# Expert rows added in DRAM by accumulating scatters, in place of two planes added in SBUF

## The chip, the cores and the metric

The kernel is one program on one core of a Trainium2 chip. The metric is device time in microseconds; before the change the median of 3 runs is 6052.65 (6050.11 to 6054.22). Engines are named as in the profile: PE (TensorE), DVE (VectorE), ACT (ScalarE), POOL (GpSimd) and SP (SyncE).

## What is computed

Two layers over x of shape (128, 128, 128), in fp32. Each layer is x = x + gnn(layernorm(x)), then x = x + ffn(layernorm(x)). Only the end of the last one, a mixture of experts, is touched:

```python
def _L1_ffn_ref(x, Wr, W1s, b1s, W2s, b2s, W1p, b1p, W2p, b2p):
    gelu = lambda t: jax.nn.gelu(t, approximate=False)
    shared = gelu(x @ W1s + b1s) @ W2s + b2s
    rw = jax.nn.softmax(x @ Wr, axis=-1)
    topw, topi = jax.lax.top_k(rw, K)                     # K = 2 of E = 8
    topw = topw / jnp.sum(topw, axis=-1, keepdims=True)
    mask = jnp.sum(jax.nn.one_hot(topi, E, dtype=topw.dtype) * topw[..., None], axis=-2)
    h = gelu(jnp.einsum('bsd,edf->bsef', x, W1p) + b1p)
    priv = jnp.einsum('bsef,efd->bsed', h, W2p) + b2p
    return shared + jnp.einsum('bsed,bse->bsd', priv, mask)
x = x + _L1_ffn_ref(_layernorm(x, axis=-1), ...)
```

There are M = 16384 tokens (128 blocks of 128), each a row of 128 floats (512 bytes). Every token goes to exactly two of the eight private experts.

## The kernel before

X, all 8.4 MB of the residual, stays in SBUF for the whole run, one token per partition and block. The work is in stages. First comes layer 0's attention, beside a sort of the 524288 edges (until about 1490 us). Then the main loop (about 1510 to 5400 us) runs over 32 chunks of four blocks in a software pipeline (G, D, E, F, H): graph aggregation, attention, feed-forward, and for H the shared expert and the router. In it DVE adds the shared expert's result to X (step "shared", L1778), ACT stores the normalised rows to xrows (L869) and the routing data, called meta, behind them (L855), and SP loads them back 28 blocks later into xstage (load_rows, L487), from where POOL scatters each row to its two expert regions in xslot (L612). Rows of xslot are 132 floats: x, the first of its two slots, the token's number, and the two weights. Regions are padded to full tiles with rows copied from the first blocks of xrows (L526).

The expert loop (about 5420 to 5970 us) runs over NT = 72 tiles of T = 512 slots, in pairs (h = 0, 1) with two buffers for everything. SP loads the next tile (load_tile, L534) and the expert's weights (L539). PE multiplies (L1297 up, L1304 down) with the gelus on ACT between them (L900). DVE works out from the slot whether this is the token's first or second expert (L1845), the row to write to (dest, L1846: the token's number, in plane 0 or plane 1 of yrows) and the weight, and multiplies PE's result by it into yst (L1855, which also empties PSUM). POOL then scatters four times 128 rows of yst to yrows (L641) and waits until they have landed before it frees the tile's buffers:

```python
pool.wait_ge(y_scattered[h], 64 * u + 64)                # L645
pool.sem_inc(y_freed, 1)                                 # L646
```

DVE waits for y_freed of two tiles back before it writes dest and yst again (vec.wait_ge(y_freed, t + 1)); PE waits for yst of two tiles back before it overwrites its bank of PSUM.

The tail: SP loads both planes of yrows, eight blocks at a time, into three buffers (L561, 32 loads of 512 KB). DVE adds each pair to X (L1863, L1864), and ACT stores X to the output (L907, 16 stores of 512 KB).

Queues matter in this order. On SP the scatter's landings are awaited before the first load of the tail. On ACT the store of xrows is followed by the copy of xT3 and then by the normalisation n1 (L776), which waits for DVE's norm1. At the start of the main loop SP stores 28 dummy blocks (L491), waits for them, then issues the first load_rows.

Of the kernel before, what the change touches and what calls it, by code (L numbers as in the profile page):

```python
# [9 lines left out]
F32 = mybir.dt.float32  # L10
# [4 lines left out]
P = 128  # L15
Q = 4
T = Q * P
# [19 lines left out]
LAG = 28  # L37
ROW = P + 4
NB8 = 8
# [14 lines left out]
class Chain:  # L54
# [12 lines left out]
    def wait(self, eng):  # L67
        eng.wait_ge(self.sem, self.i * self.per + self.n)
# [14 lines left out]
def program(nc, a, NB, NE):  # L83
# [32 lines left out]
    yrows = nc.dram_tensor("yrows", (2 * M, P), F32, kind="Internal").ap()  # L116

    with ExitStack() as ctx:
        def sb(name, shape, dt=F32):
            return ctx.enter_context(nc.sbuf_tensor(name, shape, dt))  # L120
# [4 lines left out]
        def sem(name):  # L125
            return ctx.enter_context(nc.semaphore(name))
# [23 lines left out]
        for name, shape in (  # L150
# [10 lines left out]
            if w[name] is None:  # L161
# [117 lines left out]
        in_tile = sb("in_tile", [P, Q])  # L279
        ringf = ring[:, :, :, :].rearrange("p a k w -> p (a k w)")  # L280
# [5 lines left out]
        ybuf = [t[:, lo:lo + 2 * NB8 * P].rearrange("p (o b f) -> p o b f", o=2, b=NB8)  # L286
                for t, lo in ((spare[0], 2 * T), (spare[1], 0), (spare[1], 2 * NB8 * P))]
# [82 lines left out]
        rows_in = [sem(f"rows_in{k}") for k in range(3)]  # L370
        y_freed = sem("y_freed")
        rows_added = sem("rows_added")
        gate_ready = sem("gate_ready")
        chain3 = sem("chain3")
        final_chain = sem("final_chain")
# [61 lines left out]
        def _(sp):  # L437
            def wait(sm_, value):
                sp.wait_ge(sm_, value)
                sp.sem_inc(passed, 1)  # L440
# [53 lines left out]
            wait(dummies_out, 16 * LAG)  # L494
            for stored in (xrow_out, meta_out):
                sp.sem_inc(stored, 16 * (LAG // Q))
# [59 lines left out]

            for k in range(NB // NB8):
                if k >= 3:
                    sp.wait_ge(rows_added, k - 2)
                for o in range(2):  # L560
                    sp.dma_start(ybuf[k % 3][:, o, :, :], yrows.rearrange("(o b n) f -> n o b f", o=2, n=P)[:, o, k * NB8:(k + 1) * NB8, :]).then_inc(rows_in[k % 3], 16)  # L561
            sp.wait_ge(result_out, 16 * (NB // NB8))

# [3 lines left out]
        def _(pool):  # L567
# [66 lines left out]

            pool.sem_inc(y_freed, 2)
            with pool.Fori(0, NT // 2) as u:
                for h in range(2):
                    pool.wait_ge(V3S.sem, V3S.at(u * 2 + h, "y"))
                    pool.sem_inc(passed, 1)
                    for q in range(Q):  # L640
                        pool.indirect_dma_start(  # L641
                            out=yrows, out_offset=bass.IndirectOffsetOnAxis(ap=dest[h][:, q:q + 1], axis=0),
                            in_=yst[h][:, q, :], in_offset=None, bounds_check=2 * M - 1, oob_is_err=False,
                        ).then_inc(y_scattered[h], 16)
                    pool.wait_ge(y_scattered[h], 64 * u + 64)  # L645
                    pool.sem_inc(y_freed, 1)  # L646
# [3 lines left out]
        def _(act):  # L650
# [3 lines left out]
            def copy(steps, i, name, dst, src, *waits):  # L654
                for st, what in waits:
                    act.wait_ge(st.sem, st.at(i, what))
                act.activation(dst, src, ACT.Copy).then_inc(steps.sem, 1)  # L657
# [121 lines left out]
            def iteration(i, G, D, E, F, H):  # L779
# [87 lines left out]
                if F:  # L867
                    act.wait_ge(AF.sem, AF.at(f_, "xr"))
                    act.dma_start(by_block[:, bass.ds(f_ * Q + LAG, Q), 0:P], xr.rearrange("p (q f) -> p q f", q=Q)).then_inc(xrow_out, 16)  # L869
                    copy(AF, f_, "xT3", xTb[:, :], pB0[:, :], (TF, "xT3"))  # L870
                if E:
                    act.wait_ge(VE.sem, VE.at(e, "norm1"))
                    normalised(AE2, e, "n1", a1, lambda q: a1[:, q * P:(q + 1) * P], 3)
# [30 lines left out]

            for k in range(NB // NB8):
                act.wait_ge(rows_added, k + 1)
                act.dma_start(a["out"].rearrange("b n f -> n b f")[:, k * NB8:(k + 1) * NB8, :],  # L907
                              X[:, k * NB8:(k + 1) * NB8, :]).then_inc(result_out, 16)
# [401 lines left out]
        def _(vec):  # L1310
# [8 lines left out]
            def do(chain, ins, bare=False):  # L1319

                chain.count(ins)
                chain.wait(vec)
                if bare:
                    vec.sem_inc(passed, 1)
# [255 lines left out]
            vec.wait_ge(TE.sem, TE.at(NCH - 1, f"down{E0 - 1}"))  # L1580
            do(cm, vec.tensor_tensor(dn, dn, gmall[:, :].unsqueeze(1).broadcast_to([P, NB, H0]), ALU.add))
# [5 lines left out]
            do(cm, vec.tensor_scalar(meta[:, :, 1], in_tile[:, :], float(M - T), None, op0=ALU.add))  # L1587
# [250 lines left out]
            with vec.Fori(0, NT // 2) as u:  # L1838
                c3.turn(u)
                for h in range(2):  # L1840
# [5 lines left out]
                    c3.count(vec.scalar_tensor_tensor(dest[h], is0, float(-M), col(1), ALU.mult, ALU.add))  # L1846
# [11 lines left out]

            xs = Chain(final_chain, 0)
            for k in range(NB // NB8):  # L1860
                vec.wait_ge(rows_in[k % 3], 32 * (k // 3 + 1))
                xk = X[:, k * NB8:(k + 1) * NB8, :]
                do(xs, vec.tensor_tensor(xk, xk, ybuf[k % 3][:, 0, :, :], ALU.add))  # L1863
                vec.tensor_tensor(xk, xk, ybuf[k % 3][:, 1, :, :], ALU.add).then_inc(rows_added, 1)  # L1864
# [50 lines left out]
```

## Time and profile before

| | |
|---|---|
| median of 3 runs | 6052.65 us |
| profiled execution | 6054.6 us, its span 6052.8 us |
| PE busy | 4329.8 us (72%) |
| DVE busy | 3566.7 us (59%) |
| POOL busy | 2963.7 us (49%) |
| ACT busy | 2464.5 us (41%) |
| DMA | 320.38 MB, mean 53 GB/s |

Busy time is what an engine spends in instructions; a stage's limit shows only in that stage, and the shares over the whole span mix several. The span is that of the profiled execution, which took 1.95 us more than the median of the runs.

### The profile page before, as it was taken

The numbers are of one execution on the slowest core, as the hardware profiler recorded it, in microseconds if no ns is written. First come the engines' busy times: TensorE is split into PE (matmuls) and PEld (weight loads), VectorE is DVE, ScalarE is ACT, GpSimd is POOL, SyncE is SP. The second block draws the span as 40 slices with busy tenths as digits, with TensorE's granted clock in tenths as the row PEclk, the third lists the DMA queues.
The fourth block names the chain that finished last, engine by engine and source line by source line (L and its number), as shares of the span: only waits on it lengthen the run. The fifth ranks groups of instructions, "written<-read, shape, count | busy, mean of one in ns | idle before, by whom it ended". The sixth has DMA issues, their size and how long they took to land.

```text
span 6052.8 us, 110721 instructions
## 1 busy us (share of the span) xinstructions
PE 4329.8 (72%) x28637; PEld 3093.4 (51%) x28701; DVE 3566.7 (59%) x10076; ACT 2464.5 (41%) x4956; POOL 2963.7 (49%) x2950
## 2 busy tenths in 40 slices
PE   2777687774256777777777777777777777759994
PEld 1555455553134555555555555555555555537773
DVE  8888888875245565566566556556656556631223
ACT  1545555552023344344434334434434433434441
POOL 0000000000777777777767766776776676225552
PEclk8888888877566777677667767767767767879997
DMA  3110000004222223232223222222222222124447
GB/s 105 35 35 28 34 28 34 28 34 80 30 41 35 35 42 41 39 48 41 38 37 46 39 36 45 40 36 44 39 37 40 41 39 35 34 58 141 139 139 220
DMA packets 511025, 320.38 MB, mean 53 GB/s; under 512 B 210094, under 2 KB 445662, under 8 KB 510222
## 3 DMA queue, kind: packets, MB, share of 16 engines
q0 software_dynamic: 93568, 67.73, 11.6%
q1 hardware_dynamic: 316542, 188.72, 11.3%
q10 hardware_dynamic: 100624, 60.96, 3.8%
q14 instruction: 220, 1.80, 0.1%
q8 instruction: 71, 1.16, 0.1%
HBM read 189.64 MB, written 101.00 MB: 48 GB/s over the span
## 4 chain that ended last, share of the span: by engine, by line
PE 39%; DVE 30%; issue 12%; ACT 9%; POOL 4%; DVEq 4%; DMA 2%; SPq 1%; ACTq 0%; POOLq 0%
PE pS L1102 4%; PE p L1304 4%; DVE spare L1345 4%; PE p L1114 3%; POOL spare L626 3%; PE pS L946 3%; ACT big L800 2%; PE psG L1297 2%; PE pS L1297 2%; PE p L958 2%; PE p L1074 2%; DVE X L1750 2%; PE psG L1046 2%; DVE nb_ L1376 1%; DVE nb_ L1375 1%
## 5 line engine op out<-in xcount | busy, mean ns | idle before, releaser
L626 POOL DMA_INDIRECT spare<-node_rows,gidx x2322 | 2333.5, 1005 | 773.2 <-issue 694.3
L1345 DVE TENSOR_TENSOR spare<-spare 128x2048 f32<-128x2048 f32 (+1 forms) x442 | 748.9, 1744 | 34.1 <-ACT spare L665 27.2
L601 POOL PARTITION_ALL_REDUCE gmall<-gmx x1 | 2.3, 2313 | 1413.0 <-DVE gmx L1522 1413.0
L1074 PE MATMUL p<-dm,words 128*128 (+1 forms) x6912 | 242.3, 168 | 561.2 <-ACT words L657 561.2
L657 ACT ACTIVATE words<-psG 128x1024 bf16<-128x1024 bf16 x256 | 262.1, 1024 | 633.8 <-PE psG L1046 626.5
L1074 PEld LDWEIGHTS p<-dm,words 128*128 128x128 bf16 x6912 | 214.8, 101 | 590.5 <-issue 342.5
L1603 DVE SCALAR_TENSOR_TENSOR Og<-ring_dst,pair_base,iota 128x1152 bf16 (+1 forms) x258 | 366.3, 1420 | 203.1 <-SPq L507 165.6
L1659 DVE TENSOR_TENSOR pairw<-ring,p 128x72 f32<-128x72 f32 x256 | 59.7, 233 | 659.5 <-PE p L1074 340.1
L1114 PEld LDWEIGHTS p<-vext,spare 128*128 128x128 f32 x2048 | 398.6, 296 | 52.6 <-issue 45.5
L641 POOL DMA_INDIRECT yrows<-big,small x288 | 283.4, 984 | 280.2 <-DVE sm L1849 207.8
L1114 PE MATMUL p<-vext,spare 128*128 128x17 f32 x2048 | 401.3, 345 | 9.0 <-DVE bufC L1691 5.4
L612 POOL DMA_INDIRECT xslot<-ones_zero x258 | 280.2, 1086 | 246.2 <-DMA ones_zero<-xrows 173.2
L657 ACT ACTIVATE spare<-p 128x512 f32<-128x512 f32 x256 | 149.5, 596 | 599.6 <-PE p L1109 597.0
L1046 PE MATMUL psG<-identb,Og 128*128 128x128 bf16 x2056 | 255.7, 276 | 118.9 <-DVE Og L1603 64.7
L1685 DVE TENSOR_REDUCE nmax<-pS 128x8 f32<-128x1024 f32 x128 | 156.7, 1224 | 306.6 <-PE pS L1102 302.9
L800 ACT ACTIVATE big<-pS,nmax 128x128 f32<-128x128 f32 x1024 | 277.7, 383 | 144.7 <-DVE nmax L1685 144.7
L1060 PE MATMUL psG<-spare,Og 128*128 x2304 | 243.8, 202 | 55.9 <-DVE spare L1665 42.8
L1855 DVE TENSOR_TENSOR big<-p,small 128x512 f32<-128x512 f32 x72 | 49.8, 692 | 387.1 <-PE p L1304 387.1
L946 PE MATMUL pS<-xTb,big 128*128 128x512 f32 x512 | 271.1, 657 | 0.0
L1304 PE MATMUL p<-spare,hid 128*128 128x128 f32 x2304 | 269.0, 275 | 0.0
L1304 PEld LDWEIGHTS p<-spare,hid 128*128 128x128 f32 x2304 | 262.9, 192 | 0.0
L958 PE MATMUL p<-big,hid 128*128 128x128 f32 x2048 | 262.7, 281 | 0.0
(412 smaller groups left out, 9467.0 us busy)
## 6 DMA issues: line engine op xcount, KB each, us to landing
spare<-in_m_W SPq DMA_DIRECT2D x148, 256.0 KB, 2.9
spare<-node_rows,gidx POOLq DMA_INDIRECT x2322
expert_rows<-yb SPq DMA_DIRECT2D x32, 1024.0 KB, 4.3
yb<-expert_rows ACTq DMA_DIRECT2D x32, 1024.0 KB
ring<-spare SPq DMA_DIRECT2D x258, 126.0 KB
ring<-xslot SPq DMA_DIRECT2D x74, 264.0 KB, 3.2
spare<-yrows SPq DMA_DIRECT2D x32, 512.0 KB, 8.8
ones_zero<-xrows SPq DMA_DIRECT2D x130, 67.0 KB
```

The source lines that it names most:

```text
L626: pool.indirect_dma_start(out=stage[:, h, 0, k, :], out_offset=None, in_=node_rows, in_offset=bass.IndirectOffsetOnAxis(ap=gidx[:, h, 0, k ...
L641: pool.indirect_dma_start(out=yrows, out_offset=bass.IndirectOffsetOnAxis(ap=dest[h][:, q:q + 1], axis=0), in_=yst[h][:, q, :], in_offset= ...
L657: act.activation(dst, src, ACT.Copy).then_inc(steps.sem, 1)
L800: m = act.activation(pexp[:, k, :], pS[:, k, :], ACT.Exp, bias=nmax[:, q, k:k + 1])
L946: pe.matmul(pS[:, 4 * f:4 * f + 4, :], w["f_W1"][:, e, f, :], xTb[:, :], start=True, stop=True).then_inc(TE.sem, 1)
L958: m = pe.matmul(p7[:, q * P:(q + 1) * P], hid[:, f, q * P:(q + 1) * P], w["f_W2"][:, e, f, :], start=False, stop=(f == 1), skip_group_chec ...
L1046: m = pe.transpose(OTp[:, k * P:(k + 1) * P], og(g)[:, k, :], identb[:, :])
L1074: m = pe.matmul(d8[:, k * 8:(k + 1) * 8], OT[:, k, :], dm3[:, bass.ds(block, 1), part, :].rearrange("p o f -> p (o f)"), start=(part == 0) ...
L1114: m = pe.matmul(ctxp[:, head * (HD + 1):(head + 1) * (HD + 1)], PTs[:, head, :], vext[:, q, head, :], start=True, stop=True)
L1304: m = pe.matmul(out[:, q * P:(q + 1) * P], hid1[:, f, q * P:(q + 1) * P], tile_W2[h][:, f, :], start=(f == 0 and q == 0), stop=(f == FC - ...
L1345: m = vec.tensor_tensor(y[o], x[0], x[1], op)
L1603: return vec.scalar_tensor_tensor(Og[:, bass.ds(g % OGS, 1), :, :].rearrange("p o k e -> p (o k) e"), dst, pair_base[:, bass.ds(g >> 1, 1) ...
```

## The change

The second plane of yrows goes; it has M rows for the tokens and T rows for padding. In the main loop ACT stores each chunk of X to yrows as soon as the shared expert is in it, so that yrows holds X before the expert loop. POOL waits for these stores ahead of the expert loop, and its scatters add to the rows in DRAM (compute_op=ALU.add) where before they wrote rows of their own. The token's row is its number alone. Padding rows were marked out of bounds and skipped; they now carry the number of one of the T spare rows, from a small tile, dump, which DVE makes and SP stores over two columns of the first blocks of xrows. In the tail SP copies yrows to the output, DRAM to DRAM, in 8 pieces of 16 blocks; the loads, DVE's additions and ACT's stores go.

```diff
-NB8 = 8
+NB8 = 16
-    yrows = nc.dram_tensor("yrows", (2 * M, P), F32, kind="Internal").ap()
+    yrows = nc.dram_tensor("yrows", (M + T, P), F32, kind="Internal").ap()
@@ SP, before the main loop
             wait(dummies_out, 16 * LAG)
+            sp.wait_ge(tables_ready, 1)
+            sp.dma_start(xrows.rearrange("b p w -> p b w")[:, 0:Q, P + 1:P + 3], dump[:, :, :]).then_inc(dummies_out, 16)
+            wait(dummies_out, 16 * LAG + 16)
@@ SP, the tail
             for k in range(NB // NB8):
-                if k >= 3:
-                    sp.wait_ge(rows_added, k - 2)
-                for o in range(2):
-                    sp.dma_start(ybuf[k % 3][:, o, :, :], yrows.rearrange("(o b n) f -> n o b f", o=2, n=P)[:, o, k * NB8:(k + 1) * NB8, :]).then_inc(rows_in[k % 3], 16)
+                sp.dma_start(a["out"][k * NB8:(k + 1) * NB8, :, :], yrows[k * NB8 * P:(k + 1) * NB8 * P, :].rearrange("(b n) f -> b n f", n=P)).then_inc(result_out, 16)
             sp.wait_ge(result_out, 16 * (NB // NB8))
@@ POOL, the expert loop
+            pool.wait_ge(shared_out, 16 * NCH)
             pool.sem_inc(y_freed, 2)
...
                             out=yrows, out_offset=bass.IndirectOffsetOnAxis(ap=dest[h][:, q:q + 1], axis=0),
-                            in_=yst[h][:, q, :], in_offset=None, bounds_check=2 * M - 1, oob_is_err=False,
+                            in_=yst[h][:, q, :], in_offset=None, bounds_check=M + T - 1, compute_op=ALU.add,
@@ ACT, the main loop
                     copy(AF, f_, "xT3", xTb[:, :], pB0[:, :], (TF, "xT3"))
+                if H:
+                    act.wait_ge(VH.sem, VH.at(h, "shared"))
+                    act.dma_start(yrows[0:M, :].rearrange("(b n) f -> n b f", n=P)[:, bass.ds(h * Q, Q), :], X[:, bass.ds(h * Q, Q), :]).then_inc(shared_out, 16)
@@ ACT, the tail
-            for k in range(NB // NB8):
-                act.wait_ge(rows_added, k + 1)
-                act.dma_start(a["out"].rearrange("b n f -> n b f")[:, k * NB8:(k + 1) * NB8, :],
-                              X[:, k * NB8:(k + 1) * NB8, :]).then_inc(result_out, 16)
@@ DVE
+            do(cm, vec.tensor_scalar(dump[:, :, :], in_tile[:, :].unsqueeze(2).broadcast_to([P, Q, 2]), float(M), None, op0=ALU.add))
...
-            do(cm, vec.tensor_scalar(meta[:, :, 1], in_tile[:, :], float(M - T), None, op0=ALU.add))
+            do(cm, vec.tensor_scalar(meta[:, :, 1], in_tile[:, :], float(-T), None, op0=ALU.add))
...
-                    c3.count(vec.scalar_tensor_tensor(dest[h], is0, float(-M), col(1), ALU.mult, ALU.add))
+                    c3.count(vec.tensor_copy(dest[h], col(1)))
...
-            for k in range(NB // NB8):
-                vec.wait_ge(rows_in[k % 3], 32 * (k // 3 + 1))
-                xk = X[:, k * NB8:(k + 1) * NB8, :]
-                do(xs, vec.tensor_tensor(xk, xk, ybuf[k % 3][:, 0, :, :], ALU.add))
-                vec.tensor_tensor(xk, xk, ybuf[k % 3][:, 1, :, :], ALU.add).then_inc(rows_added, 1)
```

## Rows read from the trace of the kernel before

**Rows 1.** The page, 40 slices of the span: POOL's busy tenths and the DMA rate.

```profile
POOL 0000000000777777777767766776776676225552
...
GB/s 105 35 35 28 34 28 34 28 34 80 30 41 35 35 42 41 39 48 41 38 37 46 39 36 45 40 36 44 39 37 40 41 39 35 34 58 141 139 139 220
```

**Rows 2.** Stretches of the span: expert loop; copy of pads; stores of sorted keys; tail.

```profile
core 0: us, PE busy (x) PEld busy (x) DVE busy (x) ACT busy (x) POOL busy (x), PEclk, DMA share, GB/s
...
5600.00:5800.00 200.00, 200.00 (x1187) 147.56 (x1186) 40.67 (x186) 87.19 (x135) 106.29 (x108) 1.00 0.47 141
...
5401.00:5417.00 16.00, 0.00 (x0) 0.00 (x0) 0.00 (x0) 0.00 (x0) 4.20 (x5) 0.50 0.90 156
1450.00:1463.00 13.00, 4.20 (x20) 2.69 (x20) 8.39 (x15) 2.63 (x7) 0.00 (x0) 0.64 1.01 383
...
5973.00:6050.00 77.00, 0.00 (x0) 0.00 (x0) 39.20 (x32) 0.00 (x0) 0.00 (x0) 0.50 1.11 319
```

**Rows 3.** Timeline of the expert loop: start, duration, engine, line, [idle before <-releaser].

```profile
5862.72 0.98 POOL L641 DMA_INDIRECT yrows<-big,small  x1 [2.40 <-DVE sm L1849]
...
5866.58 0.98 POOL L641 DMA_INDIRECT yrows<-big,small  x1 [0.30 <-issue]
...
5866.83 0.69 DVE L1855 TENSOR_TENSOR big<-p,small 128x512 f32<-128x512 f32 x1 [4.00 <-PE p L1304]
...
5869.07 0.22 DVE L1845 SCALAR_TENSOR_TENSOR sm<-in_tile,pair_base,ring 128x4 f32<-128x4 f32 x1 [1.55 <-POOLq L646]
...
5870.20 0.98 POOL L641 DMA_INDIRECT yrows<-big,small  x1 [2.64 <-DVE sm L1849]
...
5874.28 0.69 DVE L1855 TENSOR_TENSOR big<-p,small 128x512 f32<-128x512 f32 x1 [4.14 <-PE p L1304]
...
5877.44 0.98 POOL L641 DMA_INDIRECT yrows<-big,small  x1 [2.38 <-DVE sm L1849]
```

**Rows 4.** Timeline of POOL: the two scatters with a long idle time before them.

```profile
5648.28 0.98 POOL L641 DMA_INDIRECT yrows<-big,small  x1 [2.25 <-issue]
...
5856.76 0.98 POOL L641 DMA_INDIRECT yrows<-big,small  x1 [2.25 <-issue]
```

**Rows 5.** Groups of the expert loop: line, count, busy us, mean ns, idle before by releaser.

```profile
L641 POOL DMA_INDIRECT yrows<-big,small x288 | 283.4, 984 | 280.2 <-DVE sm L1849 207.8 <-issue 70.2 <-DVE big L1855 2.2
...
L1845 DVE SCALAR_TENSOR_TENSOR sm<-in_tile,pair_base,ring 128x4 f32<-128x4 f32 x70 | 15.5, 222 | 30.8 <-POOLq L646 30.6
```

**Rows 6.** Timeline of POOL and SP where the loop ends and the tail begins.

```profile
5969.08 0.98 POOL L641 DMA_INDIRECT yrows<-big,small  x1 [0.30 <-issue]
5971.26 1.01 SPq L561 DMA_DIRECT2D spare<-yrows  x2
```

**Rows 7.** DMA issues of the span: count, KB each, median us from issue to landing.

```profile
xrows<-spare ACTq DMA_DIRECT2D x32, 256.0 KB, 3.5
```

**Rows 8.** A gather and the SP issue behind it; durations (ns min/median/max) of indirect DMAs.

```profile
2515.79 0.95 POOL L626 DMA_INDIRECT spare<-node_rows,gidx  x1 [0.30 <-issue]
...
2519.20 0.51 SPq L504 DMA_DIRECT2D ring<-spare  x1
...
L626 POOL DMA_INDIRECT spare<-node_rows,gidx x2322: 940/947/2432, 1511.0 to 5125.0; - x194
...
L612 POOL DMA_INDIRECT xslot<-spare x56: 982/985/1807, 5150.1 to 5405.4; - x56
```

**Rows 9.** Timeline of ACT in the main loop around the place of the new store.

```profile
3565.23 0.60 ACT L657 ACTIVATE xTb<-p 128x512 f32<-128x512 f32 x1
3572.39 1.65 ACT L776 ACTIVATE bufD<-bufD,nbias,rs 128x128 f32<-128x128 f32 x4 [6.56 <-DVE nbias L1393]
```

**Rows 10.** Timeline of SP and POOL where the main loop begins.

```profile
1511.41 0.33 SPq L487 DMA_DIRECT2D ones_zero<-xrows  x1
...
1522.57 1.03 POOL L612 DMA_INDIRECT xslot<-ones_zero  x1 [0.30 <-issue]
```

More of the change, by code:

```diff
@@ L279, in program @@
         in_tile = sb("in_tile", [P, Q])
+        dump = sb("dump", [P, Q, 2])
         ringf = ring[:, :, :, :].rearrange("p a k w -> p (a k w)")
@@ L285, in program @@
         basef = pair_base[:, 0:NTAB]
-        ybuf = [t[:, lo:lo + 2 * NB8 * P].rearrange("p (o b f) -> p o b f", o=2, b=NB8)
-                for t, lo in ((spare[0], 2 * T), (spare[1], 0), (spare[1], 2 * NB8 * P))]
         XB = 8 * Q
@@ L369, in program @@
         w_in = [sem("w_in0"), sem("w_in1")]
-        rows_in = [sem(f"rows_in{k}") for k in range(3)]
         y_freed = sem("y_freed")
-        rows_added = sem("rows_added")
+        shared_out = sem("shared_out")
         gate_ready = sem("gate_ready")
         chain3 = sem("chain3")
-        final_chain = sem("final_chain")
         VA1 = Steps(sem("vector_a1"), ["penalty", "max", "prob"], first=0)
@@ L1857, in _ @@
                 c3.end()
-            xs = Chain(final_chain, 0)
-            for k in range(NB // NB8):
-                vec.wait_ge(rows_in[k % 3], 32 * (k // 3 + 1))
-                xk = X[:, k * NB8:(k + 1) * NB8, :]
-                do(xs, vec.tensor_tensor(xk, xk, ybuf[k % 3][:, 0, :, :], ALU.add))
-                vec.tensor_tensor(xk, xk, ybuf[k % 3][:, 1, :, :], ALU.add).then_inc(rows_added, 1)
 _OUT = ((128, 128, 128), "float32")
```

## The prediction

> **What bounds the kernel now.** I read the page's 40 slices first, then the table by stretches, then the groups of the expert loop, then that loop's timeline on POOL, DVE and SP, and last the ends of the chain of waits. The slices show where the change works: the last five or so, where POOL issues the expert scatters, and the last half slice, where only DMA moves [rows 1]. The table by stretches shows three regimes [rows 2]. In the expert loop TensorE is busy for all 200 us of a 200 us stretch at the full granted clock (1.00, the 2.4 GHz level), with DMA at 0.47. In the tail it is idle, and the DMA engines are full (1.11) at 319 GB/s. So the loop is bound by TensorE and the tail by DMA.
>
> The timeline of the loop tells how safe the first of these is. TensorE's beat shows in VectorE's evacuation (L1855), which follows each tile's last matmul: 5866.83 and 5874.28, so 7.45 us a tile [rows 3]. POOL's own cycle is a serial string: four scatters 1.29 apart, the last ending 4.85 us after the first began, then the wait until all have landed (L645), then y_freed, then the next tile. In this stretch POOL was behind, so its starts show the cycle that POOL alone would run: 5862.72, 5870.20, 5877.44, which is 7.48 and 7.24, mean 7.36 [rows 3]. POOL is therefore only 0.09 us a tile faster than TensorE. It was behind because it stopped twice for 1.95 us longer than usual (2.25 instead of 0.30) [rows 4], and regained this at about 0.1 us a tile; while it does, VectorE's next tile waits for y_freed (L1845 behind L646, 30.8 us of idle in the loop), which costs nothing as long as TensorE has its two tiles of lead [rows 3, 5]. This is the place where the change decides.
>
> **Part 1, the tail (gain).** Removed: 32 loads of 512 KB, 32 adds on VectorE, 16 stores of 512 KB, in all 25.2 MB through the DMA engines. The tail runs from SP's first load at 5971.26 to the span's end 6052.8: 81.5 us [rows 6]. Added: 8 copies of 1 MB from DRAM to DRAM, 8.39 MB, contiguous on both sides, issued by SP with no wait between them. Neither the size nor the form is in the trace. One bound is the stretch of the two 2 MB stores of sorted keys, long rows, 383 GB/s: 21.9 us. The other is the DRAM to DRAM copy of the pads in rows of 528 bytes, 156 GB/s: 53.8 us [rows 2]. The new copy has long runs like the first, so I take 25 us, near that end. To this comes what a transfer costs beyond its bytes: a 256 KB store lands 3.5 us after its issue [rows 7], of which 0.8 us are bytes at 319 GB/s, so 2.7 us. Tail after: 28 us, **saving 53.5 us**, bounds 57 and 25.
>
> **Part 2, the scatters (loss).** The same 288 scatters, now with an add in flight. Per tile two things can grow: the time from the last issue to its landing (call it L), and the duration of each of four issues (d each). No accumulating DMA is in the trace.
> - L. Landing is bounded by zero and by what a transfer that must read DRAM takes longer than one that reads SBUF. A scatter of before: the last one ends at 5969.08 + 0.98 = 5970.06, and SP, which waits for its landing, issues at 5971.26, 1.20 us later [rows 6]. A gather from node_rows: it ends at 2515.79 + 0.95 = 2516.74, and SP, waiting for it, issues at 2519.20, 2.46 us later [rows 8]. So L lies between 0 and 1.26 us. No gain is possible, since the write remains and a read is added. Reading SBUF and DRAM side by side, on DMA engines that are at 0.47 in the loop [rows 2], should cost less than the whole of that, so I take 0.5 us.
> - d. Gathers of 112 bytes a row take 947 ns (median), scatters of 528 bytes 985 ns, those of 512 bytes 984 ns [rows 8, 5]. Width thus costs next to nothing; but all three name each row once for reading and once for writing, and here a row has to be read from two places. Bounds: 0 (as those three forms hardly differ) and 0.98 us (twice the work). The rows lie at the low end, so I take 0.15 us, four times 0.6 us.
> - Together x = 1.1 us a tile. POOL's cycle becomes 7.36 + 1.1 = 8.46 us, 1.01 us over TensorE's 7.45. There are 72 tiles, 71 steps between them: 71 x 1.01 = 72 us, plus 1.1 us for the last tile. The two stops of 1.95 us are no longer regained: 4 us. **Loss 77 us**. Who is late: DVE waits for y_freed two tiles back, TensorE for yst two tiles back, and both fall in step with POOL.
>
> One rule speaks against the change. The trace shows one read per row and has none with two. The Trainium skill, page "Collectives: The Full Stack", section "The bandwidth ceiling: the fold count and why AG ≠ RS ≠ AR", says that an add done on the DMA path posts two read descriptors for each chunk on the same ring, and that the reads, not the adding, halve the rate; by that the time of the data alone would double in L, and the generator has twice the read entries to write, which is the second rival below.
>
> **Part 3, the rest.** ACT issues 32 stores of X (256 KB each) in the main loop, right behind the copy of xT3. The wait for "shared" is over by then, as TensorE makes xT3 only after it. Behind it stands the normalisation n1, before which ACT sits idle 6.56 us for VectorE [rows 9]; an issue of 0.4 us goes into that gap, and if the gap went, 32 x 0.4 = 13 us would show. The bytes, 8.4 MB at 319 GB/s, are 26 us of DMA time over 3.9 ms; they can delay gathers, at worst all of it, at best none: I take 2 us. POOL waits for shared_out ahead of its expert loop, where it would stand idle for TensorE's whole first tile anyway, at least one beat of 7.45 us [rows 3], against 3.5 us for such a store to land [rows 7]. The dump rows add one VectorE instruction, a wait of SP on tables_ready (which VectorE gives before SP is there) and one small DMA before load_rows(0). Behind it on SP waits the first xstage, issued at 1511.41; POOL wants it at 1522.57 [rows 10]. A small store takes some 3.5 us by [rows 7], so 4 us of a slack of some 8 go: nothing. Without that cover it would cost the 4 us once. The copy that replaces the arithmetic of dest (L1846) costs the same, 0.17 us, beside TensorE. The padding rows, formerly skipped, are now written; they belong to the same 288 issues.
>
> **Sum.** 77 + 2 - 53.5 = +25.5 us. On the profiled execution, span 6052.8: 6078. That execution took 6054.6, 1.8 more than its span and 2.0 more than the median 6052.65, so on the scale of the medians also about **6078 us**. As a formula: net = 72x - 54, zero at x = 0.75 us, the edges of 0.2% (12 us, about what a measurement can tell from no change) at 0.58 and 0.92.
>
> **The rivals.**
> - *POOL's growth is small, the tail wins* (not slower). If d is 0 and L 0.4, x = 0.4 and net is -25: 6028 us; if POOL stays under TensorE's beat altogether, 5996 to 6001. For: three forms of indirect DMA of different width have the same duration [rows 5, 8]. Against: it needs x under 0.58, of which the reading of DRAM alone may take up to 1.26. It decides from x = 0.75. The Trainium skill, page "DMA: Bandwidth & Descriptors", section "Anatomy of one DMA — SWDGE (gpsimd) path", says that many descriptors can be emitted before their extra cost shows; by that rule d is 0 and this rival is the outcome. Chance 0.33.
> - *The second read entry lengthens each issue* by a half to the whole of 0.98 us: with L 0.5, x = 2.46 to 4.42, net +123 to +264: 6176 to 6317 us. For: POOL's 0.98 us must be spent on something, and rows are what it lists. Against: the same rows as above. Chance 0.11.
> - *The copy doesn't bring what it should*: DRAM on both sides keeps it at the pads' 156 GB/s, the saving is 25, and with x = 1.1 the net is +54: 6107 us. For: the only DRAM to DRAM rows of the trace. Against: their 528 byte pieces. Chance 0.08.
>
> **How the numbers follow.** Forecast (x from 0.92 to 2.2, tail as above: +12 to +104 us, 6065 to 6157): 0.35. Between the edges (x 0.58 to 0.92, within 12 us of before): 0.13. So faster 0.33, same 0.13, slower 0.35 + 0.11 + 0.08 = 0.54. Cases of both signs are large, so the range spans them: below 6010 would need x under about 0.15 (0.08), above 6200 x over 2.7 (0.10). Range 6010 to 6200; the likeliest case's own is 6065 to 6157.
>
> **What would show it.** In the profile of after: TensorE's share in the loop under 1 and the distance between evacuations at 8.4 us rather than 7.45; VectorE's waits for y_freed in every tile, where they were 30.8 us in all [rows 5]; the mean of POOL's scatter (984 ns before) gives d, and the time from its last end to the next L1845 gives L; no VectorE work in the tail and about 28 us from SP's first copy to the end. ACT's idle before n1 should shrink by 0.4 us. Wrong is the prediction if the beat stays at 7.45, or if the tail is over 40 us.

## The result, and the profile after

| | before | after |
|---|---|---|
| median | 6051.48 us (4 runs, 6050.11 to 6054.22) | 6201.34 us (4 runs, 6191.68 to 6209.16) |
| ratio to before | | 1.0246 (95%: 1.023 to 1.0263) |
| profiled execution, its span | 6054.6, 6052.8 us | 6197.62, 6195.8 us |
| first scatter to yrows starts | 5436.53 | 5436.94 |
| last scatter to yrows starts | 5969.08 | 6164.69 |

The change costs 150 us; the forecast was +25.5, and the range ended 1.3 us below the median. The four scatter starts of the table split the difference of the two spans, 143.0 us, without a rest: 0.4 us up to the first scatter, 195.2 us more from the first to the last (727.75 against 532.55), and 52.6 us less from the last to the end (31.11 against 83.72).

The page of the kernel after, from its parts 2, 3 and 5 (the two lines of 40 slices answer to [rows 1], the groups to [rows 5]):

```profile
POOL 0000000002777777777676776776676672256665
...
GB/s 104 33 34 35 28 33 28 35 31 81 34 32 35 44 41 41 50 43 39 47 42 37 47 42 37 47 42 37 47 42 38 47 42 32 49 109 103 102 105 132
...
q0 software_dynamic: 125824, 69.82, 13.5%
...
HBM read 181.25 MB, written 109.39 MB: 47 GB/s over the span
...
L638 POOL DMA_INDIRECT yrows<-big,small x288 | 447.9, 1555 | 309.4 <-DVE sm L1845 240.0
...
L1841 DVE SCALAR_TENSOR_TENSOR sm<-in_tile,pair_base,ring 128x4 f32<-128x4 f32 x72 | 16.2, 225 | 593.0 <-POOLq L643 571.0
```

The scatter's mean is 1555 ns, where it was 984. VectorE's first instruction of a tile (L1845 before, L1841 here) waits for y_freed 571 us in all, where it was 30.6 [rows 5]: 8.2 us in each of 70 tiles (the first two find it set). Over the last slices DMA moves 102 to 109 GB/s, where it was 139 to 141 [rows 1]: the same work spread over more time.

The table by stretches, of the expert loop and of the tail; it answers to [rows 2]:

```profile
5600.00:5800.00 200.00, 165.38 (x866) 121.51 (x865) 30.96 (x139) 65.68 (x99) 123.90 (x80) 0.91 0.54 105
6170.00:6195.00 25.00, 0.00 (x0) 0.00 (x0) 0.00 (x0) 0.00 (x0) 0.00 (x0) 0.50 0.91 304
```

TensorE was busy for 200 us of 200 in the loop and now is for 165, and the mean of its granted clock is 0.91, where it was 1.00. In the tail no engine works and the copies move 304 GB/s. The timeline of POOL, VectorE and TensorE in that loop, which answers to [rows 3], and of the place where the tail begins ([rows 6]):

```profile
5701.75 1.55 POOL L638 DMA_INDIRECT yrows<-big,small  x1 [3.06 <-DVE sm L1845]
5703.60 1.55 POOL L638 DMA_INDIRECT yrows<-big,small  x1 [0.30 <-issue]
5705.47 1.55 POOL L638 DMA_INDIRECT yrows<-big,small  x1 [0.30 <-issue]
5707.32 1.55 POOL L638 DMA_INDIRECT yrows<-big,small  x1 [0.30 <-issue]
5711.78 1.55 POOL L638 DMA_INDIRECT yrows<-big,small  x1 [2.90 <-DVE sm L1845]
...
5701.78 0.69 DVE L1851 TENSOR_TENSOR big<-p,small 128x512 f32<-128x512 f32 x1
...
5710.81 0.23 DVE L1841 SCALAR_TENSOR_TENSOR sm<-in_tile,pair_base,ring 128x4 f32<-128x4 f32 x1 [8.34 <-POOLq L643]
...
5712.00 0.69 DVE L1851 TENSOR_TENSOR big<-p,small 128x512 f32<-128x512 f32 x1
...
5705.62 5.37 PE L1299 MATMUL p<-spare,hid 128*128 128x128 f32 x32
...
5715.95 3.74 PE L1299 MATMUL p<-spare,hid 128*128 128x128 f32 x32
...
6164.69 1.55 POOL L638 DMA_INDIRECT yrows<-big,small  x1 [0.30 <-issue]
6168.02 5.08 SPq L558 DMA_DIRECT2D out_x<-yrows  x8
```

POOL's cycle is in these lines. Four issues start 1.86 apart (1.55 and 0.30 between), so the string of four takes 5707.32 + 1.55 - 5701.75 = 7.12 us, where it took 4.85. Then the landing: VectorE, released by y_freed, starts 5710.81 - 5708.87 = 1.94 after the last issue's end, where that was 1.51 (5869.07 less 5866.58 + 0.98, [rows 3]). The next tile's first issue starts 0.97 after VectorE did (5711.78). The timeline names VectorE's L1845 as what ended POOL's idle time. By the code, though, POOL waits only for the evacuation (L1851) of its own tile, and that was made a cycle earlier, at 5701.78. So this 0.97 is no wait for VectorE.

VectorE's evacuation at 5712.00 follows the moment it may: TensorE had its result ready at 5710.99. That holds although TensorE's clock falls in part of the tiles. The 32 products L1299 that take 5.37 us ran at a mean granted clock of 0.68 (5705.6 to 5711.0), with 0.50, the 1.2 GHz level, from 5707 to 5709 while TensorE was busy throughout; those of the next tile take 3.74 us at 1.00. TensorE had been idle for 2.07 us until 5705.12, just ahead of the slow ones, and for 1.04 us ahead of the others. In the loop this costs nothing that shows: VectorE's evacuation waits for TensorE in five tiles only, 19.0 us in all, 17.8 of them in the first three.

Over the whole loop the cycle is (727.75 - 3 x 1.86) / 71 = 10.17 us a tile, where POOL's own was 7.36.

### The profile page after: what moved, and what is told of

Its sections match the earlier page's. It is cut to its first block, busy times and chain, and to the rows that moved or that the text cites. A ratio compares the mean times of both kernels' runs of the same rounds, so it can differ in the third digit from the quotient of the medians.

```text
span 6195.8 us, 110803 instructions
## 1 busy us (share of the span) xinstructions
PE 4386.6 (71%) x28700; PEld 3120.0 (50%) x28701; DVE 3529.4 (57%) x10045; ACT 2471.5 (40%) x4956; POOL 3109.1 (50%) x2950
## 3 DMA queue, kind: packets, MB, share of 16 engines
q0 software_dynamic: 125824, 69.82, 13.5%
HBM read 181.25 MB, written 109.39 MB: 47 GB/s over the span
## 4 chain that ended last, share of the span: by engine, by line
DVE 28%; PE 27%; issue 16%; POOL 11%; ACT 8%; DMA 5%; DVEq 4%; SPq 1%; POOLq 0%; ACTq 0%
POOL spare L622 6%; POOL yrows L638 4%; PE pS L1097 4%; DVE spare L1340 4%; DMA yrows<-big,small 4%; PE p L1109 3%; PE pS L941 3%; PE p L953 2%; ACT big L797 2%; PE p L1069 2%; DVE X L1746 2%; PE psG L1041 1%; DVE nb_ L1371 1%; DVE nb_ L1370 1%; DVEq L1646 1%
## 5 line engine op out<-in xcount | busy, mean ns | idle before, releaser
L638 POOL DMA_INDIRECT yrows<-big,small x288 | 447.9, 1555 | 309.4 <-DVE sm L1845 240.0
L1841 DVE SCALAR_TENSOR_TENSOR sm<-in_tile,pair_base,ring 128x4 f32<-128x4 f32 x72 | 16.2, 225 | 593.0 <-POOLq L643 571.0
L1299 PE MATMUL p<-spare,hid 128*128 128x128 f32 x2304 | 298.7, 293 | 0.0
L1299 PEld LDWEIGHTS p<-spare,hid 128*128 128x128 f32 x2304 | 293.8, 210 | 0.0
```

Of the source, the lines that this page charges most:

```text
L638: pool.indirect_dma_start(out=yrows, out_offset=bass.IndirectOffsetOnAxis(ap=dest[h][:, q:q + 1], axis=0), in_=yst[h][:, q, :], in_offset= ...
L1299: m = pe.matmul(out[:, q * P:(q + 1) * P], hid1[:, f, q * P:(q + 1) * P], tile_W2[h][:, f, :], start=(f == 0 and q == 0), stop=(f == FC - ...
```

## The experiments

Three theories went in. A: the price of the change lies in the adding form of the scatter, part in its issue on POOL, part in its landing, and it shows in full because POOL waits for the landing in every tile. B: it lies elsewhere, in the padding rows now written, in the stores of X, in the waits moved, or in rows that each cost more because they are read from two places. C: the slower landing alone is the price, and the issue costs nothing. The kernel before was run beside each, and "ratio" is against it on that chip (medians 6041.99 beside e1 to e4, 6049.49 beside e5 to e8, 6042.2 beside e9 and e10, 6045.99 beside e11). "Loop" is from the first scatter's start to the last one's.

**e1_noadd.** The kernel after with plain scatters; the addition of the experts' rows is left out, all else stands.

```diff
-                            in_=yst[h][:, q, :], in_offset=None, bounds_check=M + T - 1, compute_op=ALU.add,
+                            in_=yst[h][:, q, :], in_offset=None, bounds_check=M + T - 1,
```

> The changed kernel with its 288 scatters writing instead of adding, and nothing else altered (the output leaves the additions out). If the added read and its issue are the whole loss (theory A), POOL's scatter is back at about 984 ns, the expert loop at TensorE's 7.45 us a tile, and the time is the kernel before less the shorter tail: 6052 - 53 = about 6000 us. If instead the stores of X in the main loop, the dump rows or the landing of the padding rows cost something (theory B), it stays above 6020 us.

6006.54 us, ratio 0.9942 (0.9925 to 0.9958). The loop takes 537.34 us; its stretch and its scatters:

```profile
5600.00:5800.00 200.00, 200.00 (x1187) 147.56 (x1186) 40.56 (x186) 87.22 (x135) 106.04 (x108) 1.00 0.46 142
...
L638 POOL DMA_INDIRECT yrows<-big,small x288 | 282.7, 982 | 283.9 <-DVE sm L1845 211.2
```

So the adding form is nearly the whole loss: the loop of after is 190.4 us longer than this one, of the 191.4 us between the two spans. The tail (28.2 us from the first copy to the end) is a gain of its own. Theory B keeps a small part. The loop is 4.8 us longer than in the kernel before, because POOL falls behind at its end (TensorE's last evacuation is at 5963.65, and was at 5963.63). And by the medians e1 gains 35 us on the kernel before (25 to 45), where the two traces give 48.4. The rest, 3 to 23 us, stands in no trace: the first scatter starts at 5436.58, and started at 5436.53, but the profiled execution of before took 6054.6 us, where its medians beside the experiments are 6042 to 6049. What costs this rest, the stores of X for instance, stays open.

**e2_add_first and e3_add_last.** One adding scatter per tile of four, the first or the last; the others write plainly, so three quarters of the additions are left out.

```diff
+                        adds = dict(compute_op=ALU.add) if q in (0,) else {}      # e3: (3,)
-                            in_=yst[h][:, q, :], in_offset=None, bounds_check=M + T - 1, compute_op=ALU.add,
+                            in_=yst[h][:, q, :], in_offset=None, bounds_check=M + T - 1, **adds,
```

> The changed kernel with the add on the first of a tile's four scatters only; the other three write (the output leaves out their additions). Theory A, issue and landing are two separate prices on one serial string: the first scatter's issue is longer by 0.57 us, its landing is over long before the fourth's, so POOL's cycle is 7.36 + 0.57 = 7.93 us and the time is the one without adds plus 72 x (0.57 - 0.09) + 4 = about +38 us, near 6040. Theory C, what counts is the slower landing alone (or the DMA engines being kept busy): no longer cycle, within 10 us of the kernel without adds.

> The same with the add on the fourth scatter only (the output leaves out the others' additions). Theory A: issue 0.57 and landing 0.5 us both lie on POOL's string, cycle 8.43 us, time over the kernel without adds 72 x (1.07 - 0.09) + 4 = about +75 us, near 6075; the difference to the run with the add on the first scatter, about 35 us, is the landing by itself. Theory C: all of it is landing, so the time is over 6100 though only one scatter in four adds.

e2: 6054.53 us, ratio 1.002 (1.001 to 1.0029), loop 589.63. e3: 6078.87 us, ratio 1.0058 (1.0041 to 1.0075), loop 608.37. Over e1 that is 48 us (38 expected) and 72 us (75 expected). The timeline of POOL in one tile of e2 and in one of e3, each with the start of the next:

```profile
5699.63 1.58 POOL L639 DMA_INDIRECT yrows<-big,small  x1 [2.41 <-DVE sm L1846]
5701.52 1.03 POOL L639 DMA_INDIRECT yrows<-big,small  x1 [0.30 <-issue]
5702.85 1.00 POOL L639 DMA_INDIRECT yrows<-big,small  x1 [0.30 <-issue]
5704.15 0.98 POOL L639 DMA_INDIRECT yrows<-big,small  x1 [0.30 <-issue]
5708.10 1.58 POOL L639 DMA_INDIRECT yrows<-big,small  x1 [2.96 <-DVE sm L1846]
```

```profile
5711.68 1.03 POOL L639 DMA_INDIRECT yrows<-big,small  x1 [3.07 <-DVE sm L1846]
5713.01 1.00 POOL L639 DMA_INDIRECT yrows<-big,small  x1 [0.30 <-issue]
5714.32 0.98 POOL L639 DMA_INDIRECT yrows<-big,small  x1 [0.30 <-issue]
5715.60 1.58 POOL L639 DMA_INDIRECT yrows<-big,small  x1 [0.30 <-issue]
5720.01 1.02 POOL L639 DMA_INDIRECT yrows<-big,small  x1 [2.83 <-DVE sm L1846]
```

An adding issue takes 1.58, and the two plain ones behind it 1.03 and 1.00 (in e3 they belong to the next tile): the string grows by 0.65 in both. POOL waits for all four landings, and what decides is the one that comes last. So the place matters: the idle time ahead of a tile is 2.83 to 3.07 with the adding one last, against 2.41 and 2.96 in turn with it first and 2.40 to 2.64 in the kernel before [rows 3]. In the loop e3 is 18.7 us longer than e2 (24 by the medians, where about 35 was expected), so an adding scatter that isn't last still delays the landing of the plain ones behind it somewhat. That is theory A in both its halves, issue and landing. Theory C had e2 within 10 us of e1 and e3 above 6100, and is refuted by both.

**e5_rows_add and e6_rows_plain.** Scatters of 128, 96, 64 and 32 rows in place of four times 128, adding and plain; the rest of the rows is left out.

```diff
-                    for q in range(Q):
+                    for q, n in enumerate((128, 96, 64, 32)):
-                            out=yrows, out_offset=bass.IndirectOffsetOnAxis(ap=dest[h][:, q:q + 1], axis=0),
-                            in_=yst[h][:, q, :], ...
+                            out=yrows, out_offset=bass.IndirectOffsetOnAxis(ap=dest[h][0:n, q:q + 1], axis=0),
+                            in_=yst[h][0:n, q, :], ...
```

> The changed kernel with the four adding scatters of a tile cut to 128, 96, 64 and 32 rows (the rest of the rows is left out). If the longer issue is the listing of a second read entry per row, POOL's four durations fall with the rows, and the excess over the writing scatters (the next run) falls from 0.57 us in proportion: 0.57, 0.43, 0.29, 0.14. If it is a fixed price of the adding form, all four are about 0.57 us over the writing ones.

> The same 128, 96, 64 and 32 rows, writing instead of adding (additions and the other rows left out). If the issue of 0.98 us is mostly fixed, all four take 0.9 to 0.98 us; if it is rows, they fall in steps to about 0.4 us at 32 rows.

6154.43 and 6007.81 us, one run each. The timeline of POOL in one tile of e5, and in one of e6:

```profile
5699.40 1.56 POOL L638 DMA_INDIRECT yrows<-big,small  x1 [2.48 <-DVE sm L1845]
5701.27 1.43 POOL L638 DMA_INDIRECT yrows<-big,small  x1 [0.30 <-issue]
5703.00 1.42 POOL L638 DMA_INDIRECT yrows<-big,small  x1 [0.30 <-issue]
5704.73 1.32 POOL L638 DMA_INDIRECT yrows<-big,small  x1 [0.31 <-issue]
```

```profile
5707.23 0.99 POOL L638 DMA_INDIRECT yrows<-big,small  x1 [2.83 <-DVE sm L1845]
5708.52 0.92 POOL L638 DMA_INDIRECT yrows<-big,small  x1 [0.30 <-issue]
5709.75 0.93 POOL L638 DMA_INDIRECT yrows<-big,small  x1 [0.30 <-issue]
5710.98 0.87 POOL L638 DMA_INDIRECT yrows<-big,small  x1 [0.30 <-issue]
```

The adding form costs 0.57, 0.51, 0.49 and 0.45 us more at 128, 96, 64 and 32 rows. A quarter of the rows keeps four fifths of the price: a straight line through the ends is 0.41 us plus 1.25 ns a row. (The place in the string plays no part: with 128 rows in all four places, in after, each takes 1.55.) So it is mostly a fixed price of each adding instruction. A small part does grow with the rows, and it is as large as the plain form's own: that one falls by 0.12 us from 128 to 32 rows, also 1.25 ns a row. That part fits a second entry for each row, but it is 0.16 of the 0.57 us. The plain issue too is mostly fixed, as e6's first case had it.

The packet counts of queue 0 tell what form an adding scatter takes on the queue. This is the line of the page for e1, e2 and e5, in this order (after is above: 125824):

```profile
q0 software_dynamic: 93568, 69.82, 11.1%
```

```profile
q0 software_dynamic: 101632, 69.82, 11.5%
```

```profile
q0 software_dynamic: 112000, 62.74, 13.0%
```

After less e1 is 32256 packets, 112 for each of 288 scatters; e2 less e1 is 8064, again 112 for each of 72. In e5 it is 18432 in 72 tiles, 256 a tile, which is the tile's 320 rows less 4 x 16. All three fit 16 packets for a plain scatter and one packet a row for an adding one; e6, plain with the fewer rows, has 93568 again, as e1. These packets are not what the issue pays for: at 32 rows there are 16 more of them, at 128 rows 112 more, and the issue grows by 0.45 and 0.57.

**e4_defer and e10_two_planes.** Can the landing be hidden? In e4 even tiles add to one plane and odd tiles to another, so that two neighbours never touch one row, and POOL waits for the tile before only after it has issued its own. The second plane is not in the output, so half of the additions are left out of it. e10 is its control: two planes, but the wait for the own tile as in the kernel after.

```diff
-                    c3.count(vec.tensor_copy(dest[h], col(1)))
+                    c3.count(vec.tensor_scalar(dest[h], col(1), float(h * (M + T)), None, op0=ALU.add))   # e10 and e4
...
-                    pool.wait_ge(y_scattered[h], 64 * u + 64)
+                    pool.wait_ge(y_scattered[1 - h], 64 * u + 64 * h)                                     # e4 alone
                     pool.sem_inc(y_freed, 1)
```

> The changed kernel with even tiles adding to one plane and odd tiles to a second, so that POOL may wait for the landing of the tile before, behind its own tile's four issues, and not for its own (the output leaves the second plane out). If POOL's string is the bound and its landing wait is what is serial, the cycle falls from 10.2 us to the four issues, 4 x 1.86 = 7.44, plus some 0.3 to 0.5 us of waits and loop: about 7.9 us, time 6200 - 72 x 2.3 = about 6035 us. If the DMA engines, the DVE wait for y_freed or SP's late load of the next tile are the bound, it stays near 6200 or falls by less than 80 us.

> The control for the moved wait: even tiles add to one plane and odd tiles to a second, but POOL waits for its own tile's landing as in the changed kernel (the output leaves the second plane out). If the moved wait was the whole gain there, this stays at the changed kernel's 6200 us. If it was that neighbouring tiles no longer add to one plane, it falls towards 6005.

e4: 6005.32 us, ratio 0.9942 (0.9926 to 0.9959). e10: 6202.03 us, ratio 1.0267 (1.0242 to 1.0292), as the kernel after. The timeline of POOL in e4 across the border of two tiles, and the table by stretches:

```profile
5699.42 1.55 POOL L637 DMA_INDIRECT yrows<-big,small  x1 [0.30 <-issue]
5701.28 1.55 POOL L637 DMA_INDIRECT yrows<-big,small  x1 [0.30 <-issue]
...
5705.00 1.55 POOL L637 DMA_INDIRECT yrows<-big,small  x1 [0.30 <-issue]
5706.86 1.55 POOL L637 DMA_INDIRECT yrows<-big,small  x1 [0.30 <-issue]
...
5600.00:5800.00 200.00, 198.62 (x1163) 144.78 (x1162) 42.40 (x183) 86.64 (x134) 165.51 (x107) 1.00 0.71 140
```

The adding scatters cost 1.55 here too, all 288 of them, but no landing stands between tiles: 4 x 1.86 = 7.44 us a tile, against TensorE's 7.45. That fits by a hair, and TensorE is busy for 198.62 of 200 us. The time is 30 us better than expected, as the 0.3 to 0.5 us a tile put down for waits and the loop cost nothing. So the loss in the loop comes of two things together: an issue 0.57 longer, and a wait for the landing that nothing covers.

**e7_copy512.** The tail alone, on e1's plain scatters (the additions are left out): the output is copied with the partition as the outer index, so in pieces of 512 bytes, to see whether long runs matter.

```diff
-                sp.dma_start(a["out"][k * NB8:(k + 1) * NB8, :, :], yrows[k * NB8 * P:(k + 1) * NB8 * P, :].rearrange("(b n) f -> b n f", n=P))
+                sp.dma_start(a["out"].rearrange("b n f -> n b f")[:, k * NB8:(k + 1) * NB8, :], yrows[0:M, :].rearrange("(b n) f -> n b f", n=P)[:, k * NB8:(k + 1) * NB8, :])
```

> The kernel without adds, whose last copy walks token by token over the blocks, so that every piece is 512 bytes instead of long runs (output: additions left out). If the long runs are what keeps the copy near 330 GB/s, the tail grows from some 28 us towards the 54 us of the pads' rate (156 GB/s), time about 6025 us. If reading and writing DRAM at once set the rate, the tail stays at 28 us and the time at 6000.

6014.05 us (one run), 7.5 over e1 by the runs. From the first copy to the end it takes 30.1 us (5981.9 to 6012.0) against e1's 28.2 (5976.2 to 6004.4): this form costs 2 us. A stretch of e1's tail:

```profile
5975.00:6000.00 25.00, 0.00 (x0) 0.00 (x0) 0.00 (x0) 0.00 (x0) 0.00 (x0) 0.50 0.98 325
```

Over the 25 us from the first copy on, e1 and after move 336 GB/s, which is all of the 8.39 MB, and e7 moves 292. SP is busy issuing the eight copies for 22.79 us in e7 and for 5.07 in e1, so the 2 us may be the pieces' or the issue's; no run separates them. Neither DRAM on both sides nor short pieces alone explain the pads' 156 GB/s [rows 2]; what does stays open.

**e8_before_pm.** The kernel before, whole, with its two planes laid out by partition, block and plane, so that a load of the tail reads 8 KB in one piece instead of 512 bytes.

```diff
-                for o in range(2):
-                    sp.dma_start(ybuf[k % 3][:, o, :, :], yrows.rearrange("(o b n) f -> n o b f", o=2, n=P)[:, o, k * NB8:(k + 1) * NB8, :]).then_inc(rows_in[k % 3], 16)
+                sp.dma_start(ybuf[k % 3], yrows.rearrange("(n b o) f -> n b o f", n=P, o=2)[:, k * NB8:(k + 1) * NB8, :, :]).then_inc(rows_in[k % 3], 16)
```

> The kernel before (writing scatters, two planes, sum in SBUF) with the rows of the two planes laid out by partition, then block, then plane, so that a load of the tail reads 8 KB in one piece per partition where it read pieces of 512 bytes; the output is whole. The loads' 16.8 MB should go at the rate of long rows (383 to 417 GB/s) instead of some 304 to 319: 40 to 44 us instead of 53 to 55, so 10 to 14 us off a tail of 81.5: about 6040 us, a ratio of 0.998. If the stores of 512 byte pieces or the adds set the tail, no change.

6040.02 us, ratio 0.998 (0.9968 to 0.9992). Its tail moves 383 GB/s, where it was 319 [rows 2], and takes 68.4 us (5969.86 to 6038.3) instead of 81.5. That is 13 us off the tail, of the 10 to 14 expected, and 0.2% off the whole; by it this layout is the fastest whole kernel of this document, if by little.

```profile
5973.00:6036.00 63.00, 0.00 (x0) 0.00 (x0) 39.19 (x32) 0.00 (x0) 0.00 (x0) 0.50 1.05 383
```

**e9_best and e11_late_fence.** The kernel after made whole with e4's moved wait and one plane. Two tiles in flight may add to one row where the expert changes between them; there VectorE holds back the second until the first has landed (a fence, from a table by tile; in the loop's second to fourth tile always: with seven borders between experts, ten fences). In e9 it holds the evacuation, in e11 only a small signal to POOL behind it.

```diff
 # e9: ahead of the evacuation
+                        more = vec.value_load(fence[64:65, bass.ds(t, 1)], min_val=0, max_val=64)
+                        vec.wait_ge(y_scattered[1 - h], 64 * u + (64 * h - 64) + more)
                     vec.tensor_tensor(yst[h], (p5, p7)[h][:, :].rearrange("p (q f) -> p q f", q=Q), ...
 # e11: the same wait behind it, and
+                    vec.memset(fencef[0:1, 0:1], 0.0).then_inc(fenced, 1)
...
+                pool.wait_ge(fenced, u * 2 + h + 1)
```

> The changed kernel made whole with the wait moved: POOL waits for the landing of the tile before behind its own tile's four issues, all tiles add to one plane, and where a tile belongs to another expert than the one before (a token can then be in both) DVE holds its result until the tile before has landed, by a wait whose value comes from a small table; padding rows of odd tiles have spare rows of their own. The output is whole. Theory A (POOL's serial string was the bound, and only its landing wait has to go): 6005 us as with two planes, plus seven fences of some 2.7 us at most, so 6005 to 6024. If the fence or its load of a register sits on the path in every tile, 6030 or more.

> The whole kernel as in e9 (deferred wait, one plane, a fence where two tiles in flight could add to one row), but VectorE evicts the tile first and holds only a tiny signal to POOL until the tile before has landed; in e9 it held the eviction itself. Theory: e9 lost its gain in ten fenced tiles (three of the prologue, seven expert boundaries), in each of which POOL stood idle 4.3 to 5 us, as the landing was followed by VectorE's eviction (0.69 us and its start) and only then by POOL. Now only the landing, 1.9 us after the last issue's end by the trace of after, and a tiny instruction stand between: some 2.4 us idle, 2.3 us less ten times, 23 us: 0.9985 of the kernel before (about 6033 where that takes 6042). Rival: the extra work in each tile (a register loaded on VectorE, a wait more on POOL, whose cycle of 7.44 us has no slack under TensorE's 7.45) is what cost it, not the fences: then it stays at 1.003 or gets worse, with POOL's starts over 7.45 us apart in unfenced tiles.

e9: 6056.41 us, ratio 1.003 (1.0019 to 1.0041), where 6005 to 6024 was expected. e11: 6048.75 us, ratio 0.9994 (0.9984 to 1.0004), where 0.9985 was expected. Both recover the most part of the 150 us; e9 is 0.3% slower than the kernel before, and e11 can't be told from it. The timeline of POOL and VectorE at the same expert's border, in e9 and then in e11:

```profile
5713.13 1.55 POOL L639 DMA_INDIRECT yrows<-big,small  x1 [0.30 <-issue]
5718.93 1.55 POOL L639 DMA_INDIRECT yrows<-big,small  x1 [4.25 <-DVE big L1873]
...
5717.36 0.69 DVE L1873 TENSOR_TENSOR big<-p,small 128x512 f32<-128x512 f32 x1 [7.19 <-DMA yrows<-big,small]
```

```profile
5717.27 1.55 POOL L641 DMA_INDIRECT yrows<-big,small  x1 [0.30 <-issue]
5722.67 1.55 POOL L641 DMA_INDIRECT yrows<-big,small  x1 [3.84 <-DVE fencef L1878]
...
5716.99 0.69 DVE L1871 TENSOR_TENSOR big<-p,small 128x512 f32<-128x512 f32 x1 [2.68 <-PE p L1310]
5721.73 0.06 DVE L1878 MEMSET fencef<- 1x1 f32 x1 [4.05 <-DMA yrows<-big,small]
```

In e11 the tile's result was in yst at 5717.68. POOL's last issue ended at 5718.82 and it stood idle until 5722.67: 3.84 us instead of 0.30. Of these, 2.91 go until VectorE's signal starts, which waits for the landing alone, and 0.88 from the signal's end to POOL's issue. POOL has no slack to regain that, since its unfenced cycle of 7.44 us equals TensorE's beat. The groups of POOL in the loop of e9 and of e11:

```profile
L639 POOL DMA_INDIRECT yrows<-big,small x288 | 447.8, 1555 | 174.0 <-issue 89.3 <-DVE big L1873 50.7 <-DVE sm L1861 31.0
```

```profile
L641 POOL DMA_INDIRECT yrows<-big,small x288 | 447.9, 1555 | 158.6 <-issue 88.9 <-DVE fencef L1878 35.1 <-DVE sm L1863 31.0
```

e9's loop (589.26) is 50.8 us longer than e4's (538.45), and e11's (573.96) is 35.5 longer. In each the timeline of POOL has ten idle times of 3.5 to 5.2 us, at the fences: 44.3 us in e9 and 37.7 in e11 (the groups go by the releaser: e9's 50.7 holds short stops too, and e11's 35.1 lacks one fence). Less the usual 0.30 that is 34.7 of the 35.5 us in e11, so there the fences are the loss. In e9 it is 41.3 of the 50.8; the rest are short stops of POOL in other tiles, some of them behind VectorE's evacuation. The later hold gained 0.66 us a fence, about one evacuation (0.69), where 2.3 was expected, as the landing took 2.9 us at the fence shown and not 1.9 as in after; 15 us in all rather than 23. Between fences most of POOL's tiles start 7.44 us apart in e11, so the register and the wait added in each tile cost nothing that shows.

## Why the prediction was wrong

- *What bounds the kernel.* Right. POOL was 0.09 us a tile under TensorE's beat, and became the bound as soon as its cycle grew; VectorE waits for y_freed in every tile, TensorE falls in step. The form of the sum holds: with the measured x = 10.17 - 7.36 = 2.81, net = 72x - 54 gives +148, and the spans differ by 143.0 (an x taken over the whole loop already holds the 4 us of the two stops, which the formula adds again).
- *The tail.* Right: 27.8 us from SP's first copy (6168.02) to the end, where 28 was forecast, and the bytes had moved within 25 us, as forecast; the gain from the last scatter on is 52.6 us against 53.5.
- *The main loop.* The stores of X and the dump rows were put at 2 us; the first scatter starts 0.4 us later than before in the two traces (the 3 to 23 us that e1 leaves open may lie here). ACT's idle time before n1 was expected 0.4 shorter; around the same place of the trace it is 6.79 us, where it was 6.56 [rows 9]. The place shows the store (0.39 us on ACT's queue) and no loss behind it, but not the forecast shrinking.
- *L, the landing.* 0.5 us was taken; the time from the last issue's end to the next VectorE instruction grew by 0.43 (1.51 to 1.94), and the part of the cycle outside the string of issues by 2.81 - 2.28 = 0.53. Right in size; the 0.5 was a choice between 0 and 1.26 that no row had measured.
- *d, the issue.* **This is the step that failed.** 0.15 us was taken of bounds 0 and 0.98; it is 0.57, 2.28 us a tile instead of 0.6, and 72 x 1.68 = 121 us of the 123 by which the median lies above the forecast of 6078. The bounds held, the choice within them did not. Three plain forms agreed to 4%, and that was read as evidence that a fourth would too. But these rows vary only the width of a row and the direction. Not one of them adds, so they stood at no end of the range in the thing that changed, and a middle value (0.49) would have given 72 x (0.5 + 1.96) - 54 = +123.
- *The rivals.* The first needed x under 0.58, and got 2.81. It had leaned on the Trainium skill, page "DMA: Bandwidth & Descriptors", section "Anatomy of one DMA — SWDGE (gpsimd) path", by which many descriptors can be emitted before their extra cost shows. The runs agree with that as a rule on their number: 96 rows more cost 0.12 us in a plain issue and 0.24 in an adding one. What doesn't follow from it is d = 0, since 0.45 of the 0.57 us stands at 32 rows already. The second rival named the size that came (6176 to 6317), but not its cause: e5 and e6 show the price mostly fixed for each instruction, where a second entry per row would fall with the rows. That its number came is luck. The third, a slow copy, is refuted by the tail of 27.8 us.
- *The rule on two reads.* The Trainium skill, page "Collectives: The Full Stack", section "The bandwidth ceiling: the fold count and why AG ≠ RS ≠ AR", puts the halved rate of a reduce down to its two reads; by that the prediction had the time of the data double. What shows here is a landing later by 0.43 to 0.53 us, DMA at 0.54 busy in the loop, and the same 181.25 MB read from HBM on the page of after as with plain scatters in e1; what the reads of the adding form cost by themselves no row separates.
- *Chances.* Slower had 0.54, and 0.10 lay beyond the range's upper end. The prediction gives x = 2.7 for that end; by its own formula 6200 is x = 2.79. With the L taken that means d = 0.57, near the middle of d's bounds: the end was too low for a cost of which no row existed.

## What to carry to other kernels

An adding indirect scatter has a price of its own, 1.555 us of POOL instead of 0.984 here, and is not much cheaper for fewer rows (1.32 at 32); count it by instructions, and against the slack of POOL's own cycle, which a timeline shows where POOL is behind. Where it must follow another one on the same rows, the wait for the landing goes on top; moving that wait behind the next tile's issues gave 197 us here (e10 against e4), far more than the 53 us of the bytes saved, as long as the data allow it, and each place where they don't costs the whole landing again when POOL has no slack. When no row of the trace holds the operation in question, agreement among other forms narrows nothing.

## What the runs showed of the hardware

- A plain indirect scatter of 32 to 128 rows makes 16 packets, an adding one a packet for each row (e1, e2, e5, e6 and after, above), with the same bytes on the queue (69.82 MB in e1 and after).
- An adding scatter lengthens the two plain ones issued behind it, to 1.03 and 1.00 from 0.98 (e2), even across the 2.8 to 3.1 us of idle time between two tiles (e3). Why isn't shown.
- DRAM to DRAM copies of 1 MB, eight in a row, moved 336 GB/s over the 25 us from the first one (after, e1), and with 512-byte pieces the whole copy took 2 us longer of 28 (e7); loads of 8 KB pieces beside stores ran at 383, of 512 bytes at 319 (e8).
